# A post-norm transformer layer on one core: first piece of x split by a two-operand maximum, thirteen loads issued from ScalarE, one projection chunk a step sooner

## The chip, the cores and the metric

The kernel runs on one core of one Trainium2 chip. The metric is the device time of one execution in microseconds (us). Several timed executions give a median. One execution with the hardware profiler gives the trace; its span runs from the first to the last instruction of the program.

## What is computed

The reference is one layer with attention and a quantised feed-forward block, on x of 4 batches of 256 tokens and width 512, which makes 1024 tokens:

```
q, k, v = x @ Wq + bq, x @ Wk + bk, x @ Wv + bv   # 32 query heads, 8 key heads, head size 16
scores  = q k^T / 4, causal
out     = softmax(scores) v @ Wo + bo
x       = layernorm(x + out)
inter   = silu(x/128 @ Wgate^T) * (x/128 @ Wup^T)
inter_q = trunc(clip(inter * 128, -128, 127))
down    = trunc(clip(inter_q @ Wdown^T * 128, -128, 127))
x       = layernorm(x + down)
```

## The kernel before

Everything is written out by hand: each engine has its own list of instructions, and semaphores join them. TensorE is fed with pairs. Each operand is split into a high part, rounded to TensorE's 32-bit format, and a low part, the remainder; a product then takes three matmuls (high by high, high by low, low by high), each 512 columns wide.

**The start-up.** The transposed x comes in four pieces of 128 rows (`x_raw`), the weights of the projections in four pieces too. Ten matmuls on zeros are TensorE's first work (`WARM_UP`). Meanwhile GpSimd fills constants: its longest fill is `KT[0]`, 8192 elements a partition (L465). VectorE rounds the first piece of x to `xh` with a copy (L1033) and subtracts to get the low part `xl` (L1029); ScalarE rounds pieces 1 to 3 (L857) and the weights (L852 to L854), and VectorE makes their low parts (L1038 to L1042). TensorE's `first_products` multiply piece after piece for three chunks (keys, first queries, values). A chunk is 128 output rows of the projection for half of the tokens. When the accumulation of a chunk is complete (`acc_done`), ScalarE's `high` reads it out of its bank and VectorE's `low` makes the remainder; SyncE's queue then spreads both over `KT` (`stack_keys`, L291) and `QT` (`stack_queries`, L312).

**The steps.** Then come 32 attention steps, run in a loop of 40 values of i with shifted stages. At i TensorE computes the scores of step i twice: once with queries on the partitions (`scores0`, `scores1`, tiles `bank<-KT,QT`), so that VectorE can take row maxima (L1074, L1082), and, six values later, transposed and with the maxima subtracted (`scores_t`, tiles `bank<-QT,KT`). Every fourth i the maxima of four steps are transposed, split by VectorE into `max_rows` and written into `QT` by two small DMAs on SyncE's queue (`maxima`, L366); `scores_t` of these four steps waits for them. ScalarE takes the exponentials (`probabilities`, L889), GpSimd masks them (L491), TensorE multiplies with the values at i - 8 (`pv`), and ScalarE copies the result out (`copy_o`, L897).

**What is fitted in between.** The second half of x is loaded late; ScalarE's `split_x2` rounds its four pieces (L875) and GpSimd makes the low parts. TensorE multiplies them at i = 1 to 4 (`PIECE_AT`) for two chunks, and the four remaining chunks follow at the places of `CHUNK_AT`; `V_AT` is the place at which the second half's values are transposed. The fifth chunk of the first half (`UPFRONT - 1`) is read out by ScalarE after all four `split_x2`, and VectorE's `low` of it stands at i = 2, ahead of that step's second maxima. SyncE's queue also carries the outputs (`outputs`, `spread_inverse`: sums to DRAM and back, broadcast) and, at the places named in these tables, the loads for the later stages: w_o (`LOAD_WO_AT`), b_o at i = 22, x by tokens (`LOAD_X1_AT`), and the first two sets of feed-forward weights (`WEIGHTS_AT`). These are 4 + 1 + 4 + 4 = 13 DMAs. After the steps come the output projection, the first layer norm, eleven feed-forward tiles, the down projection and the second norm, which TensorE fills almost alone.

Of the kernel before, what the change touches and what calls it, by code (L numbers as in the profile page):

```python
# [5 lines left out]
ALU = mybir.AluOpType  # L6
# [8 lines left out]
P = 128  # L15
# [10 lines left out]
def layer(nc, xT, x_tok, w_qkv, b_qkv, w_o, b_o, w_gate_up, w_down, out):  # L26
# [6 lines left out]
    C = D // P  # L33
    TT = N // P
    I_TILES = w_down.shape[0]
# [3 lines left out]
    HSTEPS = STEPS // 2  # L39
# [15 lines left out]
    SEQ = [(0, K), (0, 0), (0, V), (0, 1), (0, 2), (0, 3), (1, K), (1, V), (1, 0), (1, 1), (1, 2), (1, 3)]  # L55
    STACKED = [e for e in SEQ if e[1] != V]
    K2, V2 = 6, 7
# [1 line left out]

    PIECE_AT = {1: 0, 2: 1, 3: 2, 4: 3}  # L60

    CHUNK_AT = {6: 8, 10: 9, 13: 10, 17: 11}
    V_AT = 7
    STACK_AT = {10: 6, 14: 7, 18: 8, 22: 9}

    PROJECT_AT = {32: 0, 33: 1, 34: 2, 35: 3}
# [34 lines left out]
    with ctx:  # L101
# [192 lines left out]
        def stack_queries(engine, n):  # L294
# [11 lines left out]
            for r in range(3):  # L306
# [4 lines left out]
                src = low_part(n) if r == 2 else high_part(n)  # L311
                engine.dma_start(QT[r:P:4, pairs, :].bitcast(F32), src.bitcast(F32)).then_inc(q_in[m], 16)  # L312

        def down_part(n):

            if n < TT - 1:
                return n, 0, slice(0, D), ffn_bank[4 + n % 4][:, :]
            half = n - (TT - 1)
            return TT - 1, half, slice(half * D // 2, (half + 1) * D // 2), ffn_bank[(7, 3)[half]][:, 0:D // 2]
# [15 lines left out]
        def _(sp):  # L335
# [58 lines left out]
                sp.wait_ge(inverse_out, 16 * (ch + 1))  # L394
                sp.dma_start(o_sum[:, ch % 2, :], inverse_sums[ch].unsqueeze(1).to_broadcast([H // 4, HD, HALF])).then_inc(inverse_in, 16)

            def load_wo(c):
                sp.dma_start(wo_raw[:, c, :], w_o[c * P:(c + 1) * P, :]).then_inc(wo_in[c], 16)

            def load_x1(k):  # L400
                sp.dma_start(x1[:, 2 * k:2 * k + 2, :],
                             x_tok[2 * k * P:2 * (k + 1) * P, :].rearrange("(t p) d -> p t d", p=P)).then_inc(x1_in[k], 16)

            def weights(t, slot):
                sp.dma_start(gu_raw[:, slot], w_gate_up[t]).then_inc(raw_in[slot], 16)
                sp.dma_start(wd_raw[:, slot], w_down[t]).then_inc(raw_in[slot], 16)

            key_ones(0)
            stack_keys(sp, 0, 1, (0, 2, 1))
            for c in range(C):  # L410
# [4 lines left out]
            for i in range(STEPS + LAGV + 1):  # L415
                if i and i % UNIT == 0 and i <= STEPS:
                    maxima(i // UNIT - 1)
                if i == 6:
                    key_ones(1)
                if 6 <= i <= 9:  # L420

                    stack_keys(sp, 5, *((1, (0, 2)), (1, (1,)), (0, (0, 2)), (0, (1,)))[i - 6])
                if i in STACK_AT:
                    stack_queries(sp, STACK_AT[i])
                group = (i - LAGV) // 2 - 1
                if i - LAGV >= 2 and (i - LAGV) % 2 == 0 and group < STEPS // 2 - 1:
                    outputs(group)
                if i >= STEPS + LAGV - 1:
                    last_outputs(i - (STEPS + LAGV - 1))
                for ch in range(BOUNCED):  # L430
                    if i == inverse_at(ch) + 1:
                        spread_inverse(ch)
                if i in LOAD_WO_AT:
                    sp.wait_ge(acc_done, len(SEQ))
                    load_wo(i - LOAD_WO_AT[0])
                if i == 22:
                    sp.wait_ge(st_done, 3 * HSTEPS)
                    sp.dma_start(bo_rows[:, :], b_o.partition_broadcast(P)).then_inc(bo_in, 16)
                if i in LOAD_X1_AT:
                    load_x1(LOAD_X1_AT[i])  # L440
                if i in WEIGHTS_AT:
                    weights(WEIGHTS_AT[i], WEIGHTS_AT[i])
            with sp.Fori(1, PAIRED) as i:
                for k in range(2):
                    for split in (gu_hi, gu_lo, wd_hi, wd_lo):
                        sp.wait_ge(split, 2 * i + (k - 1))
                    weights(2 * i + k, k)
            for split in (gu_hi, gu_lo, wd_hi, wd_lo):
                sp.wait_ge(split, I_TILES - 2)
            weights(I_TILES - 1, 0)  # L450
            for tt in range(TT):
                if tt < TT - 1:
                    sp.wait_ge(out_done, tt + 1)
# [389 lines left out]
        def _(act):  # L843
# [55 lines left out]
            def o_hi(ch, cols=slice(0, HALF), count=0):  # L899
# [3 lines left out]
                    act.wait_ge(st_done, 3 * (HSTEPS + 2 * UNIT))  # L903
                nc.scalar.copy(oh[half][:, c, cols], o_raw[:, ch % 2, cols]).then_inc(o_hi_done, 1)

            def split_gate_up(slot, free=None):
                if free is not None:
                    act.wait_ge(up_done, free)
                nc.scalar.copy(guh[:, slot], gu_raw[:, slot]).then_inc(gu_hi, 1)  # L909
# [20 lines left out]
                high(e)  # L930

            act.wait_ge(acc_done, UPFRONT)
            for c in range(C):
                split_x2(c)
            high(UPFRONT - 1)
            for i in range(STEPS + LAGV):
                if LAG2 <= i < STEPS + LAG2:
                    probabilities(i - LAG2)
                if i >= LAGV:
                    copy_o(i - LAGV)  # L940
                if i in CHUNK_AT:
                    high(CHUNK_AT[i])
                if i == V_AT - 2:
                    high(K2)
                    high(V2)
                if i == STEPS + LAG2 - 1:
                    deviation(0, TTH, var_done, std_done)
                for ch in range(2 * C - 1):
# [69 lines left out]
        def _(dve):  # L1018
# [11 lines left out]
                                        ALU.subtract).then_inc(x_lo, 1)  # L1030

            dve.wait_ge(x_in[0], 16)
            nc.vector.tensor_copy(xh[:, 0, :], x_raw[0][:, 0, :]).then_inc(x0_hi, 1)  # L1033
            dve.wait_ge(x0_hi, 1)
            x_low(0)
            for c in range(C):
# [108 lines left out]
            for i in range(STEPS + LAGV):  # L1145
# [3 lines left out]
                    low(CHUNK_AT[i - 1])  # L1149
                if i == 2:  # L1150
                    low(UPFRONT - 1)
                if i == V_AT - 2:
                    low(K2)
                if i and i % UNIT == 0 and i <= STEPS:
                    split_maxima(i // UNIT - 1)
# [143 lines left out]
```

## Time and profile before

| What | Value |
|---|---|
| Timed runs, median (lowest to highest of 3) | 342.32 us (338.69 to 342.56) |
| Profiled execution, device time | 341.46 us |
| Its span | 339.7 us |
| TensorE busy | 322.3 us, 95% |
| VectorE, ScalarE, GpSimd busy | 212.9, 150.1, 133.3 us |
| DMA traffic | 32.44 MB in 19278 packets, mean 96 GB/s |
| Mean granted TensorE clock | 0.987 |

A matmul's length in the trace is modelled, so a busy TensorE is not one at its peak. Where the trace names a wait, the first number of it is the idle time ahead of the instruction and the name is what ended it.

### The profile page before, as it was taken

Reading aid. Unit: us, or ns where it says so; the run is one execution under the profiler, and the core shown is the slowest. Engines: PE = TensorE matmul, PEld = TensorE weight load, DVE = VectorE, ACT = ScalarE, POOL = GpSimd, SP = SyncE. Lnnn points to the kernel's source line nnn. Section 1 sums busy time; section 2 is a strip of 40 time slices with the busy share of each in tenths; the row PEclk is TensorE's granted clock in tenths of the full one; section 3 lists DMA queues with packets and bytes.
Section 4 is the critical chain, followed back from the end, with each engine's and each line's share of the span. In section 5 each row is a group of like instructions: output and inputs, shape, how many; then the busy total and the mean of one; then the engine's idle time right before and its main releaser. Section 6 shows DMA issues by size and latency. Waiting matters only on the chain.

```text
span 339.7 us, 5315 instructions
## 1 busy us (share of the span) xinstructions
PE 322.3 (95%) x1896; PEld 245.7 (72%) x1896; DVE 212.9 (63%) x386; ACT 150.1 (44%) x283; POOL 133.3 (39%) x99
## 2 busy tenths in 40 slices
PE   5899999999999799999999999999999999999991
PEld 1686666676666466676788888888888888888891
DVE  7946768558687585298998544353534445376675
ACT  5533236556567667566335443332434232143241
POOL 9564923223446768399220444214441240000000
PEclk9999999999999899999999999999999999999996
DMA  7348732431355548211005040222112000000111
GB/s 217 100 155 267 260 104 70 145 134 39 129 156 178 185 150 245 69 62 49 15 2 185 0 184 3 93 93 93 41 51 94 0 0 1 2 28 33 62 64 63
DMA packets 19278, 32.44 MB, mean 96 GB/s; under 512 B 4408, under 2 KB 6200, under 8 KB 19256
## 3 DMA queue, kind: packets, MB, share of 16 engines
q1 hardware_dynamic: 18248, 30.32, 26.9%
q10 hardware_dynamic: 1008, 1.84, 1.6%
q8 instruction: 13, 0.21, 0.3%
q14 instruction: 9, 0.07, 0.1%
HBM read 17.04 MB, written 2.18 MB: 57 GB/s over the span
## 4 chain that ended last, share of the span: by engine, by line
PE 68%; DVE 13%; DMA 9%; SPq 3%; issue 3%; ACT 3%; POOL 0%; DVEq 0%; ACTq 0%
PE bank L555 67%; DMA xT_raw<-xT 3%; DMA QT<-max_rows 3%; DMA o_sum<-o_cols 2%; DMA inverse_sums<-sums 2%; DVE xT_hi L1033 2%; DVE x L1130 1%; DVE stats L1126 1%; SPq L291 1%; DVE o_sum L1106 1%; DVE o_sum L1099 1%; DVE x L1121 1%; ACT probs L889 1%; DVE x1T_lo L1136 1%; DVE neg_max L1082 1%
## 5 line engine op out<-in xcount | busy, mean ns | idle before, releaser
L555 PE MATMUL bank<-x1T_hi,gate_up_hi 128*128 128x512 f32 x176 | 68.7, 390 | 0.0
L555 PE MATMUL bank<-x1T_hi,gate_up_lo 128*128 128x512 f32 x176 | 68.5, 389 | 0.0
L555 PE MATMUL bank<-x1T_lo,gate_up_hi 128*128 128x512 f32 x176 | 68.5, 389 | 0.0
L889 ACT ACTIVATE probs<-bank 128x512 f32<-128x512 f32 x96 | 50.4, 597 | 27.5 <-PE bank L555 27.5
L491 POOL TENSOR_SCALAR_AFFINE_SELECT probs<-probs 128x1024 f32<-128x1024 f32 x32 | 34.9, 1091 | 46.8 <-ACT probs L889 46.8
L513 POOL TENSOR_TENSOR gate_up_lo<-gate_up_raw,gate_up_hi 128x1024 fp32r<-128x1024 f32 x11 | 27.7, 2517 | 64.5 <-ACT gate_up_hi L909 64.5
L1205 DVE TENSOR_TENSOR val<-silu_g,bank 128x512 f32<-128x512 f32 x22 | 15.1, 686 | 55.8 <-PE bank L555 54.5
L555 PE MATMUL bank<-KT,QT 128*128 128x512 f32 (+1 forms) x128 | 39.8, 415 | 1.2 <-DVE neg_max L1082 1.2
L1082 DVE TENSOR_REDUCE neg_max<-bank 128x2 f32<-128x512 f32 x64 | 40.9, 679 | 0.0
L979 ACT ACTIVATE sign<-val 128x512 bf16<-128x512 f32 x22 | 13.9, 631 | 58.0 <-DVE val L1205 58.0
L1074 DVE TENSOR_REDUCE neg_max<-bank 128x4 f32<-128x512 f32 x32 | 22.1, 690 | 26.4 <-PE bank L555 26.3
L555 PEld LDWEIGHTS bank<-x1T_hi,gate_up_lo 128*128 128x128 f32 x176 | 33.0, 188 | 6.9
L555 PEld LDWEIGHTS bank<-x1T_lo,gate_up_hi 128*128 128x128 f32 x176 | 33.0, 188 | 6.8
L555 PEld LDWEIGHTS bank<-x1T_hi,gate_up_hi 128*128 128x128 f32 x176 | 33.0, 188 | 6.7
L555 PE MATMUL bank<-w_down_hi,inter_q 128*128 128x512 f32 (+1 forms) x99 | 35.3, 365 | 0.0
L555 PE MATMUL bank<-w_down_lo,inter_q 128*128 128x512 f32 (+1 forms) x99 | 35.2, 365 | 0.0
L555 PE MATMUL bank<-QT,KT 128*128 128x256 f32 (+1 forms) x128 | 30.0, 356 | 2.5 <-DMA QT<-max_rows 2.5
L555 PE MATMUL bank<-later_keys,identity_bf 128*128 128x256 bf16 (+1 forms) x96 | 30.9, 322 | 0.1
L555 PE MATMUL bank<-probs,v_ones 128*32 128x128 f32 (+1 forms) x512 | 28.1, 338 | 0.0
L555 PEld LDWEIGHTS bank<-QT,KT 128*128 128x128 f32 x128 | 22.2, 191 | 6.6 <-DMA QT<-max_rows 3.3
L555 PEld LDWEIGHTS bank<-KT,QT 128*128 128x128 f32 x128 | 23.2, 198 | 3.3 <-DVE neg_max L1082 2.3
L555 PE MATMUL bank<-xT_hi,wqkv_hi 128*128 128x512 f32 x48 | 19.3, 425 | 4.0 <-DVE xT_hi L1033 4.0
(106 smaller groups left out, 513.5 us busy)
## 6 DMA issues: line engine op xcount, KB each, us to landing
gate_up_raw<-w_gate_up SPq DMA_DIRECT2D x11, 512.0 KB, 3.3
w_down_raw<-w_down SPq DMA_DIRECT2D x11, 256.0 KB, 3.5
QT<-chunk_hi SPq DMA_DIRECT2D x10, 256.0 KB
x<-x_tok SPq DMA_DIRECT2D x4, 512.0 KB, 5.5
out<-y SPq DMA_DIRECT2D x8, 256.0 KB, 2.0
o_raw<-o_cols SPq DMA_DIRECT2D x15, 128.0 KB
wqkv_raw<-w_qkv SPq DMA_DIRECT2D x8, 192.0 KB, 3.5
QT<-chunk_lo SPq DMA_DIRECT2D x5, 256.0 KB
```

The costliest lines, as they stand in the source:

```text
L291: engine.dma_start(KT[half][W4 * a + r:W4 * a + W4:4, a, 4 * gh:4 * gh + 4, :].bitcast(F32), src.bitcast(F32)).then_inc(k_in[gh], 16)
L491: nc.gpsimd.affine_select(out=diagonal, in_=diagonal, compare_op=ALU.is_ge, fill=0.0, base=0, pattern=[[0, 2 * REP], [1, P]], channel_mult ...
L513: nc.gpsimd.tensor_tensor(gul[:, slot], gu_raw[:, slot], guh[:, slot].bitcast(F32), ALU.subtract).then_inc(gu_lo, 1)
L555: return nc.tensor.matmul(out, lhsT, rhs, start=start, stop=stop, skip_group_check=shared)
L889: nc.scalar.activation(dst, src, ACT.Exp, scale=SCALE).then_inc(exp_done, 1)
L979: nc.scalar.activation(sign[:, k % 2, :], val[:, k % 2, :], ACT.Sign).then_inc(sign_done, 1)
L1033: nc.vector.tensor_copy(xh[:, 0, :], x_raw[0][:, 0, :]).then_inc(x0_hi, 1)
L1074: nc.vector.tensor_reduce(dst, bank[0][:, :].rearrange("p (c a k) -> p c a k", c=2, a=2), AX.X, ALU.max, negate=True).then_inc(max0, 1)
L1082: nc.vector.tensor_reduce(dst, bank[1 + c][:, :].rearrange("p (a k) -> p a k", a=2), AX.X, ALU.max, negate=True).then_inc(max1, 1)
L1099: nc.vector.reciprocal(s[:, par, :], s[:, par, :]).then_inc(sum_inv, 1)
L1106: nc.vector.reciprocal(o_sum[:, 1, cols], o_sum[:, 1, cols]).then_inc(sum_inv, 1)
L1205: nc.vector.tensor_tensor(val[:, k % 2, :], silu_g[:, k % 2, :], ffn_bank[2 * k + 1][:, :], ALU.mult).then_inc(val_done, 1)
```

## The change

Four edits are made together.

1. The high part of the first piece of x is made by VectorE with `tensor_tensor(x, x, max)`, a two-operand instruction with the same input twice, in place of the copy.
2. The 13 loads of w_o, b_o, x and the first feed-forward weights leave SyncE's list and stand in ScalarE's, at the same values of i, after that step's exponentials, copy and chunk, and ahead of its output rounding. The later weight loads stay on SyncE.
3. The chunk numbered 8 is multiplied at i = 5, not 6, and the values are transposed at i = 6, not 7. The tests with `V_AT - 2` become `V_AT - 1`, so the second half's keys and values are read out at i = 5 as before, and now ahead of chunk 8, which is read out at the same i.
4. ScalarE reads out the chunk `UPFRONT - 1` after the first `split_x2`, not after the fourth.

```diff
-    CHUNK_AT = {6: 8, 10: 9, 13: 10, 17: 11}
-    V_AT = 7
+    CHUNK_AT = {5: 8, 10: 9, 13: 10, 17: 11}
+    V_AT = 6
...
+        def weights(engine, t, slot):
+            engine.dma_start(gu_raw[:, slot], w_gate_up[t]).then_inc(raw_in[slot], 16)
+            engine.dma_start(wd_raw[:, slot], w_down[t]).then_inc(raw_in[slot], 16)
...
-                if i in LOAD_WO_AT:
-                    sp.wait_ge(acc_done, len(SEQ))
-                    load_wo(i - LOAD_WO_AT[0])
-                if i == 22:
-                    sp.wait_ge(st_done, 3 * HSTEPS)
-                    sp.dma_start(bo_rows[:, :], b_o.partition_broadcast(P)).then_inc(bo_in, 16)
-                if i in LOAD_X1_AT:
-                    load_x1(LOAD_X1_AT[i])
-                if i in WEIGHTS_AT:
-                    weights(WEIGHTS_AT[i], WEIGHTS_AT[i])
...
             act.wait_ge(acc_done, UPFRONT)
-            for c in range(C):
+            split_x2(0)
+            high(UPFRONT - 1)
+            for c in range(1, C):
                 split_x2(c)
-            high(UPFRONT - 1)
...
+                if i == V_AT - 1:
+                    high(K2)
+                    high(V2)
                 if i in CHUNK_AT:
                     high(CHUNK_AT[i])
-                if i == V_AT - 2:
-                    high(K2)
-                    high(V2)
+                if i in LOAD_WO_AT:
+                    act.wait_ge(acc_done, len(SEQ))
+                    load_wo(i - LOAD_WO_AT[0])
+                if i == 22:
+                    act.wait_ge(st_done, 3 * HSTEPS)
+                    act.dma_start(bo_rows[:, :], b_o.partition_broadcast(P)).then_inc(bo_in, 16)
+                if i in LOAD_X1_AT:
+                    load_x1(LOAD_X1_AT[i])
+                if i in WEIGHTS_AT:
+                    weights(act, WEIGHTS_AT[i], WEIGHTS_AT[i])
...
-            nc.vector.tensor_copy(xh[:, 0, :], x_raw[0][:, 0, :]).then_inc(x0_hi, 1)
+            nc.vector.tensor_tensor(xh[:, 0, :], x_raw[0][:, 0, :], x_raw[0][:, 0, :], ALU.max).then_inc(x0_hi, 1)
...
-                if i == V_AT - 2:
+                if i == V_AT - 1:
                     low(K2)
```

On SyncE, around i = 22 to 25, the small writes of the maxima stand before the change behind a 512 KB load of x (`x_94` is the tile `x1`):

```order
L386 DMA sums<-o_cols 64x1x32
L438 DMA bo_rows<-b_o 128x512
L393 DMA inverse_sums<-sums 128x32
L395 DMA o_sum<-inverse_sums 128x1x512
L401 DMA x_94<-x_tok 128x2x512
L366 DMA QT<-max_rows 2x8x256 x2
L383 DMA o_raw<-o_cols 64x512
L386 DMA sums<-o_cols 64x1x32
L401 DMA x_94<-x_tok 128x2x512
```

The same place of SyncE after the change:

```order
L390 DMA sums<-o_cols 64x1x32
L397 DMA inverse_sums<-sums 128x32
L399 DMA o_sum<-inverse_sums 128x1x512
L370 DMA QT<-max_rows 2x8x256 x2
L387 DMA o_raw<-o_cols 64x512
L390 DMA sums<-o_cols 64x1x32
```

The loads of b_o and x are gone from between; the broadcast of the sums still stands ahead of the maxima. On ScalarE the same values of i now read, after the change, so:

```order
L872 ACTIVATE probs<-bank 128x2x2x128 x3
L880 COPY o_cols<-bank 128x256
L942 DMA bo_rows<-b_o 128x512
L872 ACTIVATE probs<-bank 128x2x2x128 x3
L880 COPY o_cols<-bank 128x256
L893 DMA x_94<-x_tok 128x2x512
L954 CAST wo_hi<-wo_raw 128x512
```

Each load stands after a copy of outputs and ahead of the next exponentials. On TensorE, before the change, the end of the scores of i = 6, their transposed scores and then chunk 8 (`xT` by `wqkv`):

```order
L555 MATMUL bank<-KT,QT 128x512
L555 MATMUL bank<-later_keys,identity_bf 128x2x128
L555 MATMUL bank<-QT,KT 128x512 x2
L555 MATMUL bank<-QT,KT 128x256 x2
L555 MATMUL bank<-xT_hi,wqkv_hi 128x512
```

The same place after the change, from the end of chunk 8, which now follows the scores of i = 5, to the transposes of the values:

```order
L538 MATMUL bank<-xT_lo,wqkv_hi 128x512
L538 MATMUL bank<-later_keys,identity_bf 128x512
L538 MATMUL bank<-KT,QT 128x256 x2
L538 MATMUL bank<-KT,QT 128x512
L538 MATMUL bank<-later_keys,identity_bf 128x2x128
L538 MATMUL bank<-KT,QT 128x512
L538 MATMUL bank<-later_keys,identity_bf 128x2x128
L538 MATMUL bank<-QT,KT 128x512 x2
L538 MATMUL bank<-QT,KT 128x256 x2
L607 MATMUL bank<-identity,vT 128x128 x4
```

The chunk moved ahead of the scores of i = 6, and the transposes moved up by one step.

## Rows read from the trace of the kernel before

**Rows 1.** Waits: engine, line, what it waited for: us in total, times, longest.

```profile
PE bank L555 <- DVE xT_hi L1033: 4.0, 1, 4.0
...
PE bank L555 <- DMA QT<-max_rows: 2.5, 3, 2.1
...
PEld bank L555 <- DVE neg_max L1082: 2.3, 6, 0.8
...
PE bank L555 <- DVE neg_max L1082: 1.2, 2, 0.6
```

**Rows 2.** Timeline of the start: start us, us, engine, line, operation [idle before <-releaser].

```profile
1.39 4.45 PE L555 MATMUL bank<-zeros 128*128 128x512 bf16 x10 [1.39 <-POOL zeros L462]
...
1.77 6.92 POOL L465 MEMSET KT<- 128x8192 f32 x1
...
4.31 5.42 DVE L1033 CAST xT_hi<-xT_raw 128x512 fp32r<-128x512 f32 x1 [1.23 <-DMA xT_raw<-xT]
...
9.76 0.75 DVE L1029 TENSOR_TENSOR xT_lo<-xT_raw,xT_hi 128x512 fp32r<-128x512 f32 x1
9.79 0.62 ACT L857 CAST xT_hi<-xT_raw 128x512 fp32r<-128x512 f32 x1
...
11.28 1.07 POOL L476 MEMSET v_ones<- 128x1024 f32 x1
...
11.58 0.37 DVE L1038 TENSOR_TENSOR wqkv_lo<-wqkv_raw,wqkv_hi 128x128 fp32r<-128x128 f32 x1
...
13.03 1.35 POOL L479 TENSOR_TENSOR wqkv_lo<-wqkv_raw,wqkv_hi 128x384 fp32r<-128x384 f32 x1 [0.67 <-ACT wqkv_hi L848]
13.24 1.30 DVE L1040 TENSOR_TENSOR wqkv_lo<-wqkv_raw,wqkv_hi 128x128 fp32r<-128x128 f32 x1
...
18.75 0.69 ACT L871 ACTIVATE first_hi<-bank,b_cols 128x512 fp32r<-128x512 f32 x1 [5.81 <-PE bank L555]
```

**Rows 3.** Windows: busy us (instructions) of each engine, granted clock, DMA share, GB/s.

```profile
10.00:12.00 2.00, 2.00 (x5) 1.63 (x6) 2.00 (x6) 1.97 (x3) 2.00 (x4) 1.00 0.69 202
16.00:18.00 2.00, 2.00 (x10) 1.69 (x9) 2.00 (x4) 0.00 (x0) 0.00 (x0) 1.00 0.00 0
...
88.00:112.00 24.00, 23.78 (x227) 15.74 (x226) 18.47 (x32) 17.00 (x36) 12.68 (x11) 1.00 0.50 157
116.00:120.00 4.00, 4.00 (x27) 2.33 (x27) 1.58 (x3) 2.20 (x5) 3.43 (x3) 0.59 0.14 43
```

**Rows 4.** Timeline at i = 2 and 3, VectorE and TensorE.

```profile
35.30 0.75 DVE L1058 SCALAR_TENSOR_TENSOR chunk_lo<-bank,b_cols,chunk_hi 128x512 fp32r<-128x512 f32 x1 [0.99 <-ACT chunk_hi L871]
...
36.70 0.49 PE L555 MATMUL bank<-KT,QT 128*128 128x512 f32 x1 [0.56 <-DVE neg_max L1082]
```

**Rows 5.** Timeline at i = 25 to 28, TensorE and SyncE's queue.

```profile
109.00 0.39 PE L555 MATMUL bank<-later_keys,identity_bf 128*128 128x512 bf16 x1
...
109.09 0.45 SPq L401 DMA_DIRECT2D x<-x_tok  x1
...
109.64 1.14 SPq L366 DMA_DIRECT2D QT<-max_rows  x2
...
111.77 0.39 PE L555 MATMUL bank<-later_keys,identity_bf 128*128 128x512 bf16 x1
...
115.20 1.12 PE L555 MATMUL bank<-QT,KT 128*128 128x512 f32 x4 [2.10 <-DMA QT<-max_rows]
...
121.17 0.39 PE L555 MATMUL bank<-later_keys,identity_bf 128*128 128x512 bf16 x1
```

**Rows 6.** DMA issues: queue, count, KB each, median us from issue to landing.

```profile
inverse_sums<-sums SPq DMA_DIRECT2D x5, 16.0 KB, 2.6
```

**Rows 7.** Timeline: DMAs issued from ScalarE in the kernel before.

```profile
0.81 1.86 ACTq L845 DMA_DIRECT2D xT_raw<-xT  x4
...
22.31 1.05 ACTq L312 DMA_DIRECT2D QT<-first_lo  x1
```

**Rows 8.** Chain that ended last: start us, us, what.

```profile
22.94 1.53 SPq L291
```

More of the change, by code:

```diff
@@ L395, in spread_inverse @@
                 sp.dma_start(o_sum[:, ch % 2, :], inverse_sums[ch].unsqueeze(1).to_broadcast([H // 4, HD, HALF])).then_inc(inverse_in, 16)
[L397 to L406, printed above, removed]
             key_ones(0)
@@ L446, in _ @@
                         sp.wait_ge(split, 2 * i + (k - 1))
-                    weights(2 * i + k, k)
+                    weights(sp, 2 * i + k, k)
             for split in (gu_hi, gu_lo, wd_hi, wd_lo):
                 sp.wait_ge(split, I_TILES - 2)
-            weights(I_TILES - 1, 0)
+            weights(sp, I_TILES - 1, 0)
             for tt in range(TT):
@@ L904, in o_hi, with load_wo, load_x1 @@
                 nc.scalar.copy(oh[half][:, c, cols], o_raw[:, ch % 2, cols]).then_inc(o_hi_done, 1)
+            def load_wo(c):
+                act.dma_start(wo_raw[:, c, :], w_o[c * P:(c + 1) * P, :]).then_inc(wo_in[c], 16)
+            def load_x1(k):
+                act.dma_start(x1[:, 2 * k:2 * k + 2, :],
+                              x_tok[2 * k * P:2 * (k + 1) * P, :].rearrange("(t p) d -> p t d", p=P)).then_inc(x1_in[k], 16)
             def split_gate_up(slot, free=None):
```

## The prediction

> **What bounds the kernel now.** I read the list of waits first, because TensorE is busy for 95% of the span and only what idles it can move the end. TensorE's own waits are few: 4.0 us for the first piece of x, 2.5 us in three waits for the maxima written into QT, 1.2 us in two for VectorE's maxima; its weight loads waited 2.3 us for VectorE in six [rows 1]. The windows come next, for the rate: 5 matmuls in 2 us right after the first wait, 10 in 2 us later, although the granted clock reads 1.00 in both [rows 3]. So after the start-up wait TensorE ran at half its rate, the lower of its levels of 1.2 and 2.4 GHz, without the clock column telling it. After the long wait for QT the column does tell it: 0.59 in the window from 116 us [rows 3]. Then the timelines of these three places. From the end of the steps on TensorE works almost without a gap, and what reaches it earlier leaves it earlier: a microsecond won before is one won at the end. The sum is made against the profiled execution, 341.46 us (span 339.7), which is 0.86 below the median of 342.32.
>
> **Start-up, edit 1.** The copy of the first piece starts at 4.31 and takes 5.42 us, while GpSimd's fill of KT runs from 1.77 to 8.69 [rows 2]; a two-operand instruction of the same 512 columns takes 0.75 [rows 2]. The copy is held, and the fill is what it stands beside. Is a two-operand instruction held too? Beside a fill (v_ones, 11.28 to 12.35) one of 128 columns took 0.37; beside a GpSimd instruction that reads tensors (13.03) its neighbour took 1.30 [rows 2]. KT's fill only writes, so I take 0.75: the piece is ready at 5.06, not 9.73. TensorE is then no longer waiting for it: its ten warm-up matmuls end at 5.84 (1.39 + 4.45) [rows 2], and the first products can follow them at once, 4.0 us sooner. That there is no idle stretch should also save the half rate. Nine matmuls at 0.4 us instead of 0.2 cost 1.8 us [rows 3], so the most is 5.8.
>
> What is late next: ScalarE's rounding of the last piece ends at 10.41 (9.79 + 0.62) whatever happens on VectorE [rows 2], and after it VectorE has the last group's low parts, three of about 0.37 and one of 0.75, so 1.7 us, to near 12.2. TensorE's 27 matmuls of the first three pieces, two or three of them still at the half rate, need about 6 us from 5.84 and end near there too. The last piece's products were done for the first chunk when ScalarE read it out at 18.75 [rows 2]; that I put at 13.2. Everything behind hangs on this read-out (SyncE's spreading of keys, the second half of x, the fill of QT behind GpSimd's last low part), and moves with it. **I take 5.5**, between 4.0 (the wait alone) and 5.8; zero is a rival below.
>
> **Steps 0 to 8, edits 3 and 4.** At i = 2 VectorE sat 0.99 us before the remainder of chunk 5, whose high part ScalarE made only after the fourth piece of x had come; the second maxima stand behind it on VectorE, and TensorE then waited 0.56 [rows 4]. With edit 4 the high part comes three roundings earlier and waits for VectorE instead; piece 1 of the second half is rounded later by at most one read-out, and GpSimd is then still busy with piece 0. This stall goes. The other wait of the 1.2 us is at i = 6, where TensorE stands before VectorE's maxima of i = 5. Chunk 8 now lies there: twelve matmuls at 0.2 us are 2.4 us of cover for two maxima. The price is a new wait: the transposes of the values use the bank of chunk 8 and follow within i = 6, so they stand behind ScalarE's read-out (0.69, as in rows 2), one maximum and VectorE's remainder (0.75 [rows 4]), about 2.1 us, which TensorE's scores between them nearly fill. I count 0.3 for it. Bounds: 1.2, TensorE's waits, and 2.3, those of its weight loads [rows 1], less this. **I take 1.9.**
>
> **The loads, edit 2.** Around i = 26 the maxima are written to QT behind a load of 512 KB: x is issued at 109.09, the maxima at 109.64, and TensorE gets on at 115.20 after 2.10 us [rows 5]. A 16 KB transfer lands 2.6 us after its issue in the median [rows 6], and this one needed 5.6. Without the load the second of the two writes would be issued by 109.7 and land by 112.3; TensorE stands there at 113.10. So the wait goes, and with it the half clock behind it: from 111.77 to 121.17 are two steps, and a step without a wait takes 2.77 (109.00 to 111.77) [rows 5], so the place costs 9.40 - 5.54 = 3.86. The two other waits for the maxima, 0.4 together [rows 1], are beside w_o's and x's loads too. That makes 4.3.
>
> ScalarE pays. Four DMAs cost it 1.86 us at the start, 0.465 each [rows 7]. It is busy for 17.0 of 24 us in the steps [rows 3], so it idles 0.81 of 2.77 us; 13 issues in 13 steps (i = 18 to 30) fit on average. At i = 27 and 28 two fall into one step, at i = 23 to 25 w_o's roundings come on top. Behind a late issue stand the next exponentials, for which TensorE's next transposed scores and GpSimd's mask wait. Nothing to 3.1 us (13 issues at 1.05, the dearest that ScalarE shows [rows 7], less 13 times 0.81); most issues are of the first kind, so 0.3. **I take 4.0 for edit 2.** SyncE loses 13 issues; what it has behind them, the outputs and sums, only comes sooner. GpSimd's additions of b_o find x earlier or as before.
>
> **Sum.** 5.5 + 1.9 + 4.0 = 11.4, and 341.46 - 11.4 = **330.1 us**.
>
> **Rivals.** First, the loads still stand in the way. They run beside the maxima from another queue and take the same bandwidth, so that the small writes land as late after their issue as now, and edit 2 saves only the 0.55 us between the two issues at 109.09 and 109.64 [rows 5]. Then 1.55 us of wait and the half clock stay, and the term is 0.55 less ScalarE's 0.3: 341.46 - 5.5 - 1.9 - 0.25 = 333.8. For it speaks a DMA share of 0.50 in these steps [rows 3]; against it, that a wait for a 512 KB load in front of 16 KB looks like order within one queue. The Trainium skill, "DMA: Bandwidth & Descriptors", section "Issuing engines are not separate DMA queues", speaks for this rival: DMAs of ScalarE, SyncE and GpSimd end on the same 16 engines and interleave, and issuing from several saves only the sequencer's time. By it alone the sum is that 333.8; by rows 5 and 6 it is 330.1, and I keep the rows, since interleaving is just what lets 16 KB pass. Chance 0.14.
>
> Second, the maximum is held by GpSimd as the copy was, as the 1.30 us row shows can happen to two operands [rows 2]: edit 1 then does not do what it says, and 341.46 - 1.9 - 4.0 = 335.6. Against it the 0.37 us beside a fill. Chance 0.08.
>
> Third, ScalarE becomes a mild bound: 3.1 for its issues, not 0.3, gives 332.9. Chance 0.11.
>
> Fourth, and slower than before: ScalarE's issues take as long as the longest on SyncE's queue, 1.53 us [rows 8], when DMAs are many. Then 13 x (1.53 - 0.81) = 9.4 us are lost in the steps, each step idles TensorE, and the half clock comes back: one such place costs 3.86 - 2.10 = 1.76 beyond its wait, four of them 7.0. 341.46 - 11.7 + 16.4 = 346.2 (11.7 is the sum without the 0.3). It decides from an issue price of 1.7 us without the clock, or at 1.53 from two drops on. Chance 0.05.
>
> **How the numbers follow.** The forecast has 0.62, with a range of its own from 329.1 (5.8 + 2.3 + 4.3 won, nothing paid) to 334.5 (4.0 + 1.2 + 2.1, the wait without the clock, less 0.3). Timed runs of one kernel differ by up to 3.9 us here, so the lower end goes to 327.5; the upper goes to 335.0 to take in the first and third rival. That leaves out the second and the fourth, 0.13, and edges. About 2% is what a measurement of this kernel can tell from no change: faster by more is below 335.5. That takes the forecast, first and third rival and a third of the second: 0.89. Within 2%: 0.09, the rest with most of the fourth. Slower: 0.02.
>
> **What would show it.** Edit 1: VectorE's first maximum takes some 0.75 us, TensorE's wait for it is gone, and ScalarE's first read-out stands near 13.2. Edits 3 and 4: no wait of TensorE for VectorE's maxima in the first eight steps, a short one before the values' transposes. Edit 2: no wait for QT above 0.3 us, a clock of 1.00 through the steps, ScalarE's busy steps at i = 25 to 29 without a wait of TensorE for the exponentials. I am wrong if the half rate comes back in the start-up while TensorE waits for pieces 1 to 3, or if a wait for the maxima returns at another i.

## The result, and the profile after

The changed kernel takes 332.06 us (median of four runs, 331.39 to 334.32) where the kernel before took 341.81 beside it (338.69 to 342.56). The ratio is 0.9723, with a 95% interval from 0.9678 to 0.9767. The profiled execution took 332.31 us, its span is 330.6; before it was 341.46 and 339.7. The forecast of 330.1 was 2.0 too low. The forecast put the gain at three places, so the trace has to be read at these three places.

TensorE's waits, in the list of waits (engine, line, waited for: us in total, times, longest), which answers to [rows 1]:

```profile
PE bank L538 <- DMA QT<-max_rows: 2.7, 1, 2.7
PE bank L538 <- POOL zeros L445: 1.4, 1, 1.4
PE bank L538 <- POOL oT_lo L480: 0.7, 1, 0.7
PE bank L538 <- DMA QT<-first_lo: 0.4, 1, 0.4
```

The 4.0 us for the first piece of x and the 1.2 us for VectorE's maxima are gone. The 2.5 us for the maxima written into QT were to go too; a single wait of 2.7 us stands in their place.

The timeline of the start, which answers to [rows 2]:

```profile
1.77 6.93 POOL L448 MEMSET KT<- 128x8192 f32 x1
...
4.46 0.69 DVE L1034 TENSOR_TENSOR xT_hi<-xT_raw 128x512 fp32r<-128x512 f32 x1 [1.38 <-DMA xT_raw<-xT]
...
5.30 1.56 PE L538 MATMUL bank<-xT_hi,wqkv_hi 128*128 128x512 f32 x3
...
13.09 0.69 ACT L854 ACTIVATE first_hi<-bank,b_cols 128x512 fp32r<-128x512 f32 x1
```

The maximum runs in the middle of the same fill and takes 0.69 us where the copy took 5.42. TensorE goes from its warm-up straight into the products (the first three still at the half rate, as forecast: 1.56 us, where three later ones take 0.84), and ScalarE's first read-out stands at 13.09, not 18.75. The windows (of each engine the busy time and the instructions, then granted clock, DMA share, GB/s) show that the half rate of [rows 3] is gone with the idle stretch, 11 matmuls where there were 5:

```profile
10.00:12.00 2.00, 2.00 (x11) 1.65 (x10) 2.00 (x5) 1.86 (x3) 1.98 (x5) 1.00 0.76 210
```

The place around the maxima is next. Step n stands for i = n; the pair of step n is the two 16 KB writes of maxima that are issued at i = n, and TensorE waits for them two steps later. The timeline of steps 27 to 30 (ACTq and SPq are the DMAs issued from ScalarE and SyncE):

```profile
110.38 0.35 ACTq L315 DMA_DIRECT2D gate_up_raw<-w_gate_up  x1
110.77 0.45 ACTq L316 DMA_DIRECT2D w_down_raw<-w_down  x1
111.34 0.61 SPq L399 DMA_DIRECT2D o_sum<-inverse_sums  x1
...
112.77 1.13 SPq L370 DMA_DIRECT2D QT<-max_rows  x2
113.37 0.33 ACTq L315 DMA_DIRECT2D gate_up_raw<-w_gate_up  x1
113.74 0.46 ACTq L316 DMA_DIRECT2D w_down_raw<-w_down  x1
...
120.04 0.97 PE L538 MATMUL bank<-QT,KT 128*128 128x512 f32 x4 [2.72 <-DMA QT<-max_rows]
```

This is the stall of [rows 5] again, one pair of maxima later. At step 24 the pair now lands in time. At step 28 two sets of weights, 0.75 MB each, go out on ScalarE's queue just ahead of the pair and beside it, and a broadcast of 256 KB stands ahead of it on SyncE's own queue. The second 16 KB write was issued at 113.37 and landed at 120.00. In the windows of 4 us the DMA engines are full just then, and TensorE works a third of the time:

```profile
108.00:112.00 4.00, 4.00 (x35) 2.57 (x35) 2.97 (x7) 3.49 (x8) 4.00 (x5) 1.00 0.28 82
112.00:116.00 4.00, 4.00 (x48) 2.53 (x47) 3.75 (x7) 3.00 (x7) 4.00 (x4) 1.00 0.93 278
116.00:120.00 4.00, 1.32 (x11) 0.80 (x7) 2.51 (x4) 1.30 (x3) 2.70 (x3) 1.00 0.92 281
120.00:124.00 4.00, 3.96 (x39) 2.72 (x43) 1.95 (x4) 2.49 (x6) 2.45 (x3) 1.00 0.58 187
```

Where the 9.1 us of span came from is read from the start of TensorE's scores of some steps. e10 is a second profile of the changed kernel, below.

| us | step 0 | step 8 | step 28 | first gate/up product | span |
|---|---|---|---|---|---|
| before | 28.51 | 51.86 | 121.17 | 170.23 | 339.7 |
| after | 22.84 | 44.48 | 110.24 | 161.77 | 330.6 |
| after, again (e10) | 22.69 | 43.76 | 109.93 | 160.28 | 329.4 |

From line to line: the start-up won 5.67 us (5.82 in e10), steps 0 to 8 another 1.71 (2.28), steps 8 to 28 another 3.55 (3.14). From step 28 to the first gate/up product 2.47 (1.29) were given back. The rest lies behind that product: from it to the end it is 169.5 us before, 168.8 after and 169.1 in e10; with the loads back on SyncE's queue (e2 below) it is 169.5 again.

### The profile page after: what moved, and what is told of

Its sections match the earlier page's. It is cut to its first block, busy times and chain, and to the rows that moved or that the text cites. A ratio compares the mean times of both kernels' runs of the same rounds, so it can differ in the third digit from the quotient of the medians.

```text
span 330.6 us, 5315 instructions
## 1 busy us (share of the span) xinstructions
PE 318.2 (96%) x1896; PEld 244.1 (74%) x1896; DVE 207.3 (63%) x386; ACT 150.0 (45%) x283; POOL 133.1 (40%) x99
## 4 chain that ended last, share of the span: by engine, by line
PE 86%; DMA 4%; SPq 4%; DVE 2%; ACT 2%; issue 1%; POOL 0%; DVEq 0%; ACTq 0%; POOLq 0%
PE bank L538 85%; SPq L291 2%; DMA QT<-max_rows 2%; DMA QT<-first_lo 2%; SPq L404 1%; PE bank L722 1%; ACT x1T_hi L912 1%; PE bank L650 1%; DVE stats L1249 0%; DVE y L1247 0%; ACT first_hi L854 0%; SPq L312 0%; DVE mag L1195 0%; DVE q_int L1244 0%; ACT sign L1010 0%
## 5 line engine op out<-in xcount | busy, mean ns | idle before, releaser
L474 POOL TENSOR_SCALAR_AFFINE_SELECT probs<-probs 128x1024 f32<-128x1024 f32 x32 | 35.9, 1123 | 45.8 <-ACT probs L872 45.8
L538 PE MATMUL bank<-KT,QT 128*128 128x512 f32 (+1 forms) x128 | 38.7, 408 | 0.0
L538 PE MATMUL bank<-probs,v_ones 128*32 128x128 f32 (+1 forms) x512 | 27.4, 332 | 0.0
L538 PEld LDWEIGHTS bank<-later_keys,identity_bf 128*128 128x128 bf16 x96 | 9.2, 96 | 17.2 <-issue 14.3
```

The source lines that it names most:

```text
L474: nc.gpsimd.affine_select(out=diagonal, in_=diagonal, compare_op=ALU.is_ge, fill=0.0, base=0, pattern=[[0, 2 * REP], [1, P]], channel_mult ...
L538: return nc.tensor.matmul(out, lhsT, rhs, start=start, stop=stop, skip_group_check=shared)
```

## Experiments

All ratios are to the kernel before, run beside it on the same chip. The theory was that three separate stalls had been removed (a copy held by a fill, VectorE's maxima, 16 KB behind 512 KB on one queue) and that a fourth had come up because the bytes on ScalarE's queue delay the small writes. The main rival for the last point: it comes from SyncE's own queue.

**e1, the copy put back.**

```
-nc.vector.tensor_tensor(xh[:, 0, :], x_raw[0][:, 0, :], x_raw[0][:, 0, :], ALU.max)
+nc.vector.tensor_copy(xh[:, 0, :], x_raw[0][:, 0, :])
```

> The changed kernel with edit 1 alone undone: the first piece of x is again rounded by the copy. Theory: the copy is held until GpSimd's fill of KT is over, TensorE waits 4 us for it and then runs at half rate for nine matmuls, so the first scores start near 28.5 us as in the kernel before and the whole is about 5.7 us above the changed kernel, near 337.8. Rival (the start-up was bound by the data anyway, and the gain came from later steps): less than 2 us above it.

Measured: 338.02 us (337.09 to 339.0), ratio 0.9881 [0.9815, 0.9946]; step 0 at 28.39, so all but 0.12 of the 5.67 us is given back. The copy in the timeline, TensorE's wait for it, and one window:

```profile
4.28 5.45 DVE L1034 CAST xT_hi<-xT_raw 128x512 fp32r<-128x512 f32 x1 [1.20 <-DMA xT_raw<-xT]
```

```profile
PE bank L538 <- DVE xT_hi L1034: 4.0, 1, 4.0
```

```profile
10.00:12.00 2.00, 2.00 (x5) 1.61 (x6) 2.00 (x6) 1.97 (x4) 2.00 (x4) 0.50 0.73 194
```

Here the clock column reads 0.50 for the same 5 matmuls beside which [rows 3] reads 1.00: the half rate that the prediction counted from the matmuls is the lower level of the clock, after 4.0 us of idling.

**e7, the copy put back, with the fill standing still.** The rival was that the copy of these columns is slow by itself.

```
-nc.gpsimd.memset(KT[0][:, :, :, :].bitcast(F32), 0.0)
+nc.gpsimd.memset(KT[0][:, 0, 0:6, :].bitcast(F32), 0.0)
+pool.wait_ge(x0_hi, 1)
+nc.gpsimd.memset(KT[0][:, 0, 6:8, :].bitcast(F32), 0.0)
+nc.gpsimd.memset(KT[0][:, 1, :, :].bitcast(F32), 0.0)
...
-nc.vector.tensor_tensor(xh[:, 0, :], x_raw[0][:, 0, :], x_raw[0][:, 0, :], ALU.max)
+nc.vector.tensor_copy(xh[:, 0, :], x_raw[0][:, 0, :])
```

> The first piece of x is split by the one-operand copy, as before, but GpSimd's fill of KT stands still meanwhile: it is cut in pieces, 3072 columns first, the other 5120 only after the copy. Theory (the copy is slow only because the fill stands beside it): the copy takes under 0.8 us, TensorE starts as soon as in the changed kernel and the time is within 1 us of its 332. Rival (the copy of these 512 columns is slow by itself, by its rounding or its source): it takes 5 us again and the time is that of the copy put back, 338.

Measured: 332.43 us (330.9 to 333.41), ratio 0.9738 [0.9677, 0.9798]. The timeline of the start:

```profile
1.77 2.65 POOL L448 MEMSET KT<- 128x3072 f32 x1
...
4.36 0.43 DVE L1037 CAST xT_hi<-xT_raw 128x512 fp32r<-128x512 f32 x1 [1.28 <-DMA xT_raw<-xT]
...
4.85 0.96 POOL L450 MEMSET KT<- 128x1024 f32 x1 [0.42 <-DVE xT_hi L1037]
```

The same copy takes 0.43 us, less than the maximum's 0.69, when GpSimd does nothing beside it. So the copy is not slow, it was shut out by the fill: shown from both sides. The Trainium skill, "SBUF — State Buffer", section "Who interferes with whom", has a rule for it: a VectorE copy in a mode that uses two ports takes the port pair shared with GpSimd as a whole or waits, while an instruction with two inputs from SBUF collides only with a GpSimd instruction that reads there. The runs agree with both halves: 5.45 and 0.43 us for the copy, 0.69 for the maximum beside a fill; that the copy runs in such a mode no row names. The second half shows where GpSimd reads (timeline of the changed kernel), 0.70 us for what takes 0.28 elsewhere:

```profile
8.97 0.28 DVE L1043 TENSOR_TENSOR wqkv_lo<-wqkv_raw,wqkv_hi 128x128 fp32r<-128x128 f32 x1
...
10.26 0.68 POOL L456 TENSOR_SCALAR_AFFINE_SELECT later_keys<-later_keys 128x512 bf16<-128x512 bf16 x1
10.39 0.70 DVE L1043 TENSOR_TENSOR wqkv_lo<-wqkv_raw,wqkv_hi 128x128 fp32r<-128x128 f32 x1
```

**e5 and e6, the steps.** e5 undoes edits 3 and 4, e6 edit 4 alone.

```
e5 and e6:
-            split_x2(0)
-            high(UPFRONT - 1)
-            for c in range(1, C):
+            for c in range(C):
                 split_x2(c)
+            high(UPFRONT - 1)
e5 alone (and i == V_AT - 1 back to i == V_AT - 2, on ScalarE and VectorE):
-    CHUNK_AT = {5: 8, 10: 9, 13: 10, 17: 11}
-    V_AT = 6
+    CHUNK_AT = {6: 8, 10: 9, 13: 10, 17: 11}
+    V_AT = 7
```

> Edits 3 and 4 undone: chunk 8 at step 6, the values at step 7, the last piece-0 rounding and the second half's key and value roundings in their old places; the maximum and the loads as changed. In the traces the first eight steps became 1.7 us shorter with these two. Theory (the two edits remove the two waits for VectorE's maxima): those waits come back, together 1.2 us, the steps 0 to 8 take 23.3 us instead of 21.6, the time rises by 1.5 to 2 us to about 333.8. Rival (the stage is shorter only because the second half of x, loaded after the start-up, comes sooner relative to it): steps 0 to 8 stay at 21.6 and the time at 332.

> Only the place of one ScalarE rounding (the high part of chunk 5) goes back behind the four pieces of x; chunk 8 stays one step sooner. The prediction put 0.56 us of TensorE's wait at i = 2 to this edit and the rest (0.6 of 1.2, with the weight loads' waits up to 1.9 in all) to the other. Theory: the wait at i = 2 returns, some 0.6 us more than the changed kernel, 332.7. Rival (with the start-up five microseconds sooner the fourth piece of x is late now, so the place costs more than before): over 1.5 us.

Measured: e5 333.33 us (332.66 to 334.48), ratio 0.9776 [0.9719, 0.9833]; e6 333.04 (332.72 to 333.53), 0.9772 [0.9721, 0.9823]. These intervals overlap that of the changed kernel, so the stage decides: from step 0 to step 8 it is 23.35 us before, 22.56 in e5, 21.17 in e6, 21.64 and 21.07 in the two profiles of the changed kernel. TensorE's timeline in e5 has one wait in this stage,

```profile
38.03 0.49 PE L538 MATMUL bank<-KT,QT 128*128 128x512 f32 x1 [0.62 <-DVE neg_max L1082]
```

which lies 15.4 us behind step 0, as the second wait before did (44.71, 16.2 behind). The wait of [rows 4], 8.2 us behind step 0, is in neither e5 nor e6. So edit 3 is worth the 1.39 us between e5 and e6, and edit 4 no more than 0.1 here: the earlier start-up had already removed its stall. Of the two waits that were expected back in e5 one came, and the one expected in e6 did not. Beside the old start-up it is different: in e1 step 0 is as late as before, and with both edits the stage takes 21.08 us, 2.27 less than before, without a wait for the maxima. So edit 4 or an earlier start-up removes the stall at step 2, and the two gains do not add up.

**e2, the loads back on SyncE's queue** (all 13 issues of edit 2, in their old places).

```
-act.dma_start(x1[:, 2 * k:2 * k + 2, :], ...)      # and w_o, b_o, weights(act, ...)
+sp.dma_start(x1[:, 2 * k:2 * k + 2, :], ...)       # and w_o, b_o, weights(sp, ...)
```

> The changed kernel with edit 2 alone undone: all 13 loads are again in SyncE's list. Theory: edit 2 saved 3.6 us in the steps up to i = 28 and lost 3.0 at i = 30, and won 1.2 after, so undoing it costs about 1.8 us: near 333.9, with the wait for the maxima back at i = 26 and gone at i = 30. Rival, the forecast's own term: 4.0 us, near 336.1.

Measured: 336.57 us (335.25 to 338.97), ratio 0.9849 [0.9771, 0.9927], so 4.3 us (0.0126 of 341.81) above the changed kernel. The theory, 1.8, missed; its rival, the forecast's own 4.0, came near. The timeline shows the stall of [rows 5] again at the pair of step 24, behind x on the same queue, with the lower clock in the window behind it:

```profile
100.77 0.65 SPq L399 DMA_DIRECT2D o_sum<-inverse_sums  x1
101.46 0.45 SPq L405 DMA_DIRECT2D x<-x_tok  x1
102.01 1.14 SPq L370 DMA_DIRECT2D QT<-max_rows  x2
...
108.33 1.51 PE L555 MATMUL bank<-QT,KT 128*128 128x512 f32 x4 [3.38 <-DMA QT<-max_rows]
```

```profile
108.00:112.00 4.00, 3.67 (x23) 2.31 (x24) 0.35 (x1) 2.23 (x5) 2.07 (x2) 0.57 0.18 54
```

The wait is 3.38 us, not 2.10. The second write landed 5.7 us after its issue (102.62 to 108.29) where it took 4.9 before (110.25 to 115.16), and TensorE stood there 2.3 us after the issue, not 2.9. The stall of step 28 is gone, as expected: the second write landed 2.0 us after its issue. Yet from step 28 to the first gate/up product e2 takes 51.3 us, where the changed kernel takes 51.5, and other waits stand there:

```profile
PE bank L555 <- POOL oT_lo L497: 1.4, 2, 0.8
...
PE bank L555 <- ACT probs L889: 0.6, 1, 0.6
```

So the move of the loads is worth more beside the other edits (4.3) than what it brought on the way from before to after (1.7, below).

**e8, the dose.** The third and fourth load of x go out with the weights, 2.5 MB in place of 1.5.

```
-LOAD_X1_AT = {23: 0, 25: 1, 29: 2, 30: 3}
+LOAD_X1_AT = {23: 0, 25: 1, 27: 2, 28: 3}
```

> Dose: the third and fourth load of x, 512 KB each, go out at steps 27 and 28 with the two sets of weights, not at 29 and 30, all on ScalarE's queue. So 2.5 MB instead of 1.5 MB are in flight when the maxima of step 28 are written to QT. Theory (the bytes in flight on the other queue delay the small writes): the wait of TensorE for these maxima grows from 2.7 us to 4 to 6 us and the clock drops behind it; the time is 334 to 338. Rival (the wait comes from SyncE's own queue, where the sum broadcast stands in front of the maxima): the wait stays near 2.7 and the time at 332.

Measured: 335.21 us (334.01 to 336.59), ratio 0.9825 [0.9762, 0.9887]. The wait and the windows:

```profile
PE bank L538 <- DMA QT<-max_rows: 4.2, 1, 4.2
```

```profile
112.00:116.00 4.00, 4.00 (x47) 2.56 (x46) 3.46 (x6) 2.77 (x7) 3.65 (x4) 1.00 1.02 329
116.00:120.00 4.00, 1.02 (x7) 0.52 (x5) 1.64 (x3) 1.29 (x3) 1.31 (x2) 0.97 1.06 287
120.00:124.00 4.00, 2.79 (x20) 1.76 (x20) 0.85 (x2) 1.58 (x3) 2.58 (x3) 0.50 0.56 174
```

The second write now landed 8.1 us after its issue (113.06 to 121.17), the wait grew from 2.7 to 4.2 us and the clock fell behind it. Bytes on the other queue do delay the small writes. The rival as it stood (the wait stays near 2.7) is out; whether SyncE's own queue has a part of its own was left to e12.

**e3 and e4, less in flight.** e3 puts only the four weight loads back on SyncE, where the second set is issued behind the maxima (at 114.40). e4 leaves all on ScalarE and spreads them.

```
e3: -weights(act, WEIGHTS_AT[i], WEIGHTS_AT[i])   +weights(sp, WEIGHTS_AT[i], WEIGHTS_AT[i])
e4: -LOAD_X1_AT = {23: 0, 25: 1, 29: 2, 30: 3}    +LOAD_X1_AT = {23: 0, 25: 1, 31: 2, 33: 3}
    -WEIGHTS_AT = {27: 0, 28: 1}                  +WEIGHTS_AT = {26: 0, 29: 1}
```

> The changed kernel with only the four loads of feed-forward weights back in SyncE's list; w_o, b_o and x stay on ScalarE. Theory: the wait at i = 30 comes from 1.5 MB of weights in flight beside the maxima; behind the maxima in one list they cannot be. The wait of 2.7 us goes and the time is near 329.4. Rival: the maxima lie late because the broadcast of the sums stands ahead of them in SyncE's queue and any load on a second queue slows that: the wait stays above 2 us, near 332.

> The changed kernel with all 13 loads on ScalarE, but the weights at i = 26 and 29 in place of 27 and 28, and the third and fourth load of x at i = 31 and 33 in place of 29 and 30, so that few bytes are in flight when the maxima of i = 28 are written. Theory: the wait at i = 30 goes below 0.5 us and the time is near 329.5. Rival (a second queue slows the maxima at whatever i it is used): a wait of 1 to 3 us returns at i = 26, 30 or 34, near 331 to 333.

Measured: e3 330.9 us (329.54 to 333.08), 0.9693 [0.9618, 0.9769]; e4 330.32 (330.14 to 330.55), 0.9656 [0.9597, 0.9715]. The waits, first of e3, then of e4:

```profile
PE bank L540 <- DMA QT<-max_rows: 1.1, 1, 1.1
```

```profile
PE bank L538 <- DMA QT<-max_rows: 0.5, 1, 0.5
```

In these two profiles the wait at step 28 is shorter than in those of the changed kernel, e4's 0.5 us about as the theory said; e3's was to go and did not. In e3 the first set of weights stands ahead of the maxima on SyncE's own queue (issued from 110.66, the maxima from 111.92), and the second write still landed 5.0 us after its issue.

**e9, e10, e11: does that make a better kernel?** e9 spreads further (x at 22, 26, 33, 34, weights at 25 and 30), e10 is the changed kernel again, e11 is e4 again, all on one chip.

```
e9: -LOAD_X1_AT = {23: 0, 25: 1, 29: 2, 30: 3}    +LOAD_X1_AT = {22: 0, 26: 1, 33: 2, 34: 3}
    -WEIGHTS_AT = {27: 0, 28: 1}                  +WEIGHTS_AT = {25: 0, 30: 1}
```

> Where the dose test led: the same loads on ScalarE's queue, but no more than 1.3 MB between two pairs of maxima, and none just ahead of a pair: x at steps 22, 26, 33 and 34, the weights at 25 and 30. Theory (bytes in flight delay the maxima): at step 28 nothing is left in flight, no wait of TensorE for the maxima above 0.3 us, no half clock through the steps; the time is 329 to 330.5. Rival (what was left of that wait in the kernel with the weights apart is the sum broadcast of 256 KB on SyncE's own queue): a wait of 0.5 to 1 us stays and the time is at 330.5 or more.

> The changed kernel itself, beside the two others on the same chip. Both theories: 332 us, a wait for the maxima of 1.5 to 3 us near step 30. If its time there is 330 or less, what the two others win is the chip's and not theirs.

> The kernel with weights at steps 26 and 29 and x at 31 and 33 once more, beside the changed kernel on the same chip. Theory: 1.2 to 2 us less than the changed kernel, a wait for the maxima of about 0.5 us. Rival (its first result was a chip's chance): the same time as the changed kernel within 0.5 us.

Measured: e9 332.61 us (331.27 to 334.21), ratio 0.9715 [0.9681, 0.975]; e10 331.39 (330.57 to 332.63), 0.9691 [0.966, 0.9722]; e11 330.87 (329.54 to 332.46), 0.9668 [0.9635, 0.9702]. TensorE's wait at step 28, first in e10, then in e11:

```profile
118.38 0.96 PE L538 MATMUL bank<-QT,KT 128*128 128x512 f32 x4 [1.38 <-DMA QT<-max_rows]
```

```profile
118.63 0.98 PE L538 MATMUL bank<-QT,KT 128*128 128x512 f32 x4 [1.96 <-DMA QT<-max_rows]
```

The wait scatters from execution to execution: 2.72 and 1.38 us in the same kernel, 0.5 and 1.96 in e4 and e11, which are one kernel too. So e11 wins 0.5 us beside e10 with overlapping intervals, the rival holds, and no version is shown to beat the changed kernel. e9 missed its forecast of 329 to 330.5. At step 28 its maxima landed 3.6 us after the issue and TensorE did not wait, as the theory said; but its timeline at steps 22 to 26 has a new wait:

```profile
95.51 0.34 ACTq L942 DMA_DIRECT2D bo_rows<-b_o  x1
...
95.88 0.49 ACTq L893 DMA_DIRECT2D x<-x_tok  x1
...
96.68 0.48 SPq L397 DMA_DIRECT2D inverse_sums<-sums  x1
101.94 0.64 SPq L399 DMA_DIRECT2D o_sum<-inverse_sums  x1
102.68 1.13 SPq L370 DMA_DIRECT2D QT<-max_rows  x2
...
106.18 0.96 PE L538 MATMUL bank<-QT,KT 128*128 128x512 f32 x4 [0.98 <-DMA QT<-max_rows]
```

x now goes out beside another small write, the inverse sums (16 KB), which landed 5.2 us after its issue (3.3 in the changed kernel, 97.01 to 100.27). SyncE waits for it before it issues the broadcast and then the maxima, so that, as far as this one trace shows, a load beside the first link of this chain makes the last one late. Waits of 0.38 us for ScalarE's copy of the outputs, near 110 us, and of 0.71 for the exponentials, near 141, are new too; their cause was not followed up.

**e12, the broadcast behind the maxima on SyncE's queue.**

```
-sp.wait_ge(inverse_out, ...); sp.dma_start(o_sum[...], inverse_sums[ch]...)   # step inverse_at + 1
 maxima(i // UNIT - 1)
+sp.wait_ge(inverse_out, ...); sp.dma_start(o_sum[...], inverse_sums[ch]...)   # step inverse_at + 2
```

> The changed kernel with one swap on SyncE's queue: the broadcast of the inverse sums (256 KB) is issued just behind the pair of maxima, not just ahead of it. ScalarE's loads stay, so the bytes in flight on its queue are those of the changed kernel. Theory A (the bytes on ScalarE's queue alone delay the maxima): they land 5 to 7 us after their issue at step 28 as in the changed kernel, the wait is 1.5 to 2.7 us and the time 331 to 332. Theory B (what delays them is the broadcast that stands in front of them on their own queue; ScalarE's loads only make that broadcast slower): they land within 4 us, the wait is under 0.5 us and the time 329 to 330.5, unless VectorE, which waits for the broadcast a step later, passes the delay on: then 332 to 334 with TensorE's wait for VectorE's maxima in its place.

Measured: 337.3 us (335.97 to 339.46), ratio 0.9845 [0.9801, 0.9889], so 5.3 us above e10 by the ratios (0.0154 of 341.81). The waits of TensorE, then those of VectorE for the broadcast:

```profile
PE bank L544 <- DVE neg_max L1081: 6.0, 3, 3.6
...
PE bank L544 <- DMA QT<-max_rows: 0.4, 1, 0.4
```

```profile
DVE o_raw L1123 <- DMA o_sum<-inverse_sums: 19.9, 5, 6.0
```

In the changed kernel VectorE's line is 5.3 us in 3. TensorE's wait for the maxima in QT is under 0.5, as theory B said, though they landed in 4.3 us, between its 4 and theory A's 5; and the exception that it named decides the time, at a higher price than expected: VectorE stands before the broadcast, its row maxima stand behind that, and TensorE waits for them.

The landing times of the second write of a pair, read from the trace's semaphore events, put the two causes side by side:

| pair, kernel | on SyncE's queue just ahead | on ScalarE's, just ahead or beside | issue to landing, us |
|---|---|---|---|
| step 12, after | nothing | nothing | 1.9 |
| step 24, e12 | nothing | x, 512 KB, issued 3.0 us earlier | 1.9 |
| step 24, after | broadcast | x, 512 KB, issued 3.0 us earlier | 3.8 |
| step 24, e2 (before) | broadcast and x, 512 KB | nothing | 5.7 (4.9) |
| step 28, e12 | nothing | weights, 1.5 MB | 4.3 |
| step 28, e3 | broadcast and weights, 0.75 MB | nothing | 5.0 |
| step 28, e4 (e11) | broadcast | weights, 0.75 MB, issued 2.4 (2.2) us later | 4.1 (5.4) |
| step 28, after (e10) | broadcast | weights, 1.5 MB | 6.6 (5.3) |
| step 28, e8 | broadcast | weights and x, 2.5 MB | 8.1 |

So both hold: what stands ahead on the same queue costs 1 to 2 us a piece (1.9, 3.8, 4.9 to 5.7), and what runs beside it from the other queue costs some 2 us too (4.3 against 1.9 with nothing ahead on its own, 5.3 to 6.6 and 8.1 with the broadcast). The scatter is wide: the ten profiles with the changed kernel's loads around step 24 have 3.1 to 3.9 there, the six with its loads around step 28 have 5.3 to 6.6, so that e11's 5.4 does not differ from them. What has landed costs nothing: at step 16 of the changed kernel the broadcast is issued 3.7 us ahead of the second write, which takes 2.0. Steps 24 and 28 are different places, and in e12 the steps lie a few microseconds later, so the sizes are rough and the order of the cases is what is shown.

The Trainium skill, "DMA: Bandwidth & Descriptors", section "Issuing engines are not separate DMA queues", states that DMAs from different engines run on the same 16 DMA engines and interleave. e8 and the line of e12 at step 28 agree. By its second sentence, that several issuing engines save only the sequencer's time, edit 2 would have been worth nearly nothing; the 4.3 us between e2 and the changed kernel do not agree with that: at step 24 the small write landed after 5.7 us with x ahead on its own queue, and after 3.8 with x on the other.

## Why the prediction was right, and where not

**Start-up, right.** 5.67 us (5.82 in e10) against a forecast of 5.5. The maximum took 0.69 for 0.75, the first read-out came at 13.09 for 13.2, the half rate is gone. e1 and e7 show the cause. The second rival (the maximum is held as the copy was) is out by the row of 0.69.

**Steps 0 to 8, the size right, two of its parts not.** 1.71 and 2.28 us against 1.9. Edit 4 was to end the stall at step 2; by e6 and e5 that stall had gone with the earlier start-up, and what the forecast gave it lies elsewhere: edit 3 is worth 1.39, and 0.79 came to the stage before either edit (23.35 to 22.56 in e5). Beside the old start-up the 1.9 is about what the two edits bring (2.27 in e1); the sum added it to the start-up's gain as if the two were independent, and that the stage came out near 1.9 all the same is in part luck. The price was put at 0.3 before the values' transposes. There TensorE did not wait (the row of the transposes at 42.09 names no wait). It waited 0.44 at step 4 for the DMA of the queries in one profile of the changed kernel, and not at all in the other:

```profile
33.02 0.39 PE L538 MATMUL bank<-later_keys,identity_bf 128*128 128x512 bf16 x1 [0.44 <-DMA QT<-first_lo]
...
42.09 0.63 PE L607 MATMUL bank<-identity,vT 128*128 128x128 f32 x4
```

**Edit 2, the step that failed.** The prediction said that the wait goes "and with it the half clock behind it", and that there would be no wait for QT above 0.3 us; a wait for the maxima at another i was its own sign of being wrong, and it came. At step 24 the forecast came true: no wait, and 3.55 us (3.14) less up to step 28, against the 3.86 forecast for this place. But 2.47 (1.29) were given back behind step 28, where TensorE now waits for the maxima, so that the term is 1.7 us by the first profile (9.1 - 5.67 - 1.71), 2.2 by e10 (10.3 - 5.82 - 2.28), and not 4.0. What was missed is in the rows it used. A landing of 2.6 us [rows 6] was taken for a small write with no load ahead on its queue; in the changed kernel that was 3.8 at step 24, where TensorE came late enough, and 6.6 at step 28, where it did not. In the kernel before, the stall at step 24 had let step 28 pass: its second write landed 2.0 us after its issue (124.32 to 126.30). e2 and e3 show the same between them: both have the weights on SyncE's queue, and the second write of step 28 landed after 2.0 us in e2, which stalls at step 24, and after 5.0 in e3, which does not. Once the first stall was gone the second place came into reach: two sets of weights, which the prediction costed as issues on ScalarE and not as 1.5 MB beside the next maxima. The pair of step 20 stands beside the loads of w_o. The prediction counted its wait in the kernel before (0.22 us) as gone; in the first profile after it is gone, in e10 it is longer (0.57 to 0.78 in e1, e5 and e7):

```profile
94.22 0.97 PE L538 MATMUL bank<-QT,KT 128*128 128x512 f32 x4 [0.67 <-DMA QT<-max_rows]
```

A premise failed with this step: "a microsecond won before is one won at the end". e2 has edits 1, 3 and 4 alone. At step 8 it is 8.03 us ahead of the kernel before (43.83 for 51.86), at the end 4.6 (span 335.1 for 339.7). From step 8 to step 28 it takes 70.48 us where the kernel before takes 69.31, and from there to the first gate/up product 51.3 for 49.1. So 4.0 was a fair size for edit 2 as the last of the four (4.3), but then the other three are worth 4.6 of span and not 7.4. Whichever edit the loss is booked to, it arises behind step 8.

The first rival named this mechanism ("they run beside the maxima from another queue and take the same bandwidth") for the pair of step 24. It is wrong there and right one pair later, and in e10, for 0.67 us, one pair earlier.

**ScalarE's price, right in kind.** Its 13 issues took 0.33 to 0.46 us each in the timeline, and no wait of TensorE for the exponentials is in its list. The third and fourth rival are out.

**The clock** stayed at 1.00 through the steps, as forecast, in this profile. In e1, e5, e6 and e8 it did not, so the forecast had less ground than it seemed (below).

## What to carry to other kernels

A small transfer on the critical path is delayed by what stands ahead of it on its own queue and by what interleaves from the others: moving the loads to another queue removes the first and leaves the second, so after such a move look at each later small write for the bytes in flight beside it. When a stall is removed, walk on to the next place of the same kind: its old slack may have been the stall's own gift. A one-operand copy on VectorE that takes twelve times its usual time beside a GpSimd fill is shut out, not slow; another form of the instruction, or a fill cut in two around it, gives the time back.

## What was not expected

**Which waits cost the clock.** The length of TensorE's wait for the maxima of step 28 did not tell whether the lower level followed. With 2.72 (after), 2.14 (e7), 1.96 (e11) and 1.38 us (e10) the granted clock from 112 to 132 us was 1.00; with 1.66 (e1), 1.80 (e5), 1.81 (e6) and 4.19 us (e8) it was 0.91, 0.91, 0.91 and 0.83. In e6 the shorter wait thus costs more than in the changed kernel (52.22 us from step 28 to the first gate/up product, 51.53 after):

```profile
118.86 0.97 PE L538 MATMUL bank<-QT,KT 128*128 128x512 f32 x4 [1.81 <-DMA QT<-max_rows]
```

```profile
112.00:132.00 20.00, 18.19 (x157) 12.16 (x157) 10.30 (x17) 12.68 (x27) 12.64 (x12) 0.91 0.56 184
```

What decides it is left open; no experiment here changed the clock alone.

**The copy waits past the fill.** In e1 the long fill ends at 8.69, but the copy only at 9.73, although it needs 0.43 us. Three short fills of GpSimd follow the long one up to 9.45 (the last from 8.93, 0.52 us), and a pause up to 9.68. So the copy was not let in at the first change of instruction, but near the end of the whole row of fills. That is read from this one order of rows, with GpSimd's spans only roughly recorded, and was not tried by itself.
